# Graph attention and feed-forward kernel: unread matmuls, bias products and x turns re-placed in the first stage, score matmuls over 128 rows

**Profile.** How to read it: one execution, slowest core, us unless ns; L and a number is a source line. 1 busy time by engine, 2 the same in 40 slices (tenths; PEclk the granted TensorE clock), 3 DMA queues, 4 the chain that set the end, 5 groups by cost and what they waited for, 6 DMA issues and landing times.

```text
span 2041.6 us, 26937 instructions
## 1 busy us (share of the span) xinstructions
PE 1885.4 (92%) x8883; PEld 1500.9 (74%) x8961; DVE 1253.4 (61%) x3744; ACT 1031.9 (51%) x2542; POOL 830.0 (41%) x1003
## 2 busy tenths in 40 slices
PE   5777769999999999999999999999999999999996
PEld 3545447777777778777778777777777778888885
DVE  4234355556565777666574867566565877676666
ACT  3243335565565565565565565564565564344431
POOL 4101121344353543444353543443453534455454
PEclk7555559999999999999999999999999999999998
DMA  5000000000000000000000000100000000000001
GB/s 204 30 27 16 16 0 1 0 17 1 6 1 1 16 22 26 25 13 1 6 1 1 16 22 27 37 1 1 6 1 1 11 11 16 6 1 1 0 1 42
DMA packets 31017, 32.28 MB, mean 16 GB/s; under 512 B 1288, under 2 KB 29216, under 8 KB 30880
## 3 DMA queue, kind: packets, MB, share of 16 engines
q1 hardware_dynamic: 29328, 27.27, 4.0%
q10 hardware_dynamic: 1424, 3.28, 0.4%
q0 software_dynamic: 128, 0.02, 0.0%
HBM read 22.17 MB, written 8.39 MB: 15 GB/s over the span
## 4 chain that ended last, share of the span: by engine, by line
PE 71%; ACT 18%; issue 5%; DVE 4%; DMA 1%; POOL 0%; ACTq 0%; POOLq 0%; DVEq 0%
PE bank L846 24%; ACT w L547 7%; PE bank L773 7%; PE bank L689 7%; PE bank L691 6%; PE bank L690 6%; PE bank L810 4%; PE bank L761 3%; PE bank L749 2%; PE bank L730 2%; ACT w L573 2%; ACT L573 2%; PE bank L819 2%; ACT L590 2%; PE bank L737 1%
## 5 line engine op out<-in xcount | busy, mean ns | idle before, releaser
L846 PE MATMUL bank<-w,gelu 128*128 128x256 f32 x3072 | 736.6, 383 | 1.2 <-DVE xs L1141 1.0
L846 PEld LDWEIGHTS bank<-w,gelu 128*128 128x128 f32 x3072 | 565.1, 190 | 103.2 <-issue 30.2
L590 ACT ACTIVATE gelu<-bank,bias 128x512 f32<-128x512 f32 x384 | 266.1, 693 | 555.8 <-PE bank L691 555.1
L689 PE MATMUL bank<-nT_hi,w_hi 128*128 128x512 f32 x768 | 364.7, 475 | 13.2 <-ACT gelu L590 11.8
L691 PE MATMUL bank<-nT_hi,w_lo 128*128 128x512 f32 x768 | 303.6, 395 | 0.0
L690 PE MATMUL bank<-nT_lo,w_hi 128*128 128x512 f32 x768 | 303.5, 395 | 0.0
L404 POOL TENSOR_TENSOR xin<-xin,heads_out 128x256 f32<-128x256 f32 (+1 forms) x52 | 45.6, 876 | 533.0 <-DVE heads_out L1059 533.0
L396 POOL TENSOR_TENSOR rstd_n<-vareps_n,half_neg 128x4 f32<-128x4 f32 x96 | 97.4, 1014 | 341.9 <-DVE vareps_n L1072 341.9
L773 PEld LDWEIGHTS bank<-xh,hT 128*128 128x128 f32 x1024 | 153.9, 224 | 77.0 <-DVE hT L1049 42.3
L547 ACT ACTIVATE w<-w,top,edged 128x128 f32<-128x128 f32 x512 | 204.0, 485 | 0.0
L773 PE MATMUL bank<-xh,hT 128*128 128x34 f32 x1024 | 158.0, 305 | 44.8 <-DVE hT L1049 29.6
(11 more groups left out here) (115 smaller groups left out, 2556.8 us busy)
## 6 DMA issues: line engine op xcount, KB each, us to landing
xin<-in_x_dram SPq DMA_DIRECT2D x16, 512.0 KB, 4.4
out_dram<-xs SPq DMA_DIRECT2D x16, 512.0 KB, 2.8
adj_in<-in_adj_dram SPq DMA_DIRECT2D x16, 256.0 KB, 2.9
xs<-in_L_gnn_W_dram SPq DMA_DIRECT2D x6, 512.0 KB, 10.3
w<-in_L_gnn_W_dram SPq DMA_DIRECT2D x3, 1024.0 KB, 8.6
attw<-in_L_gnn_attn_w_dram ACTq DMA_DIRECT2D x1, 768.0 KB, 9.4
gamma<-in_L_gnn_g_dram ACTq DMA_DIRECT2D x2, 384.0 KB, 12.4
shift<-in_L_gnn_beta_dram ACTq DMA_DIRECT2D x2, 384.0 KB, 13.1
```

The costliest lines, as they stand in the source:

```text
L590: act.activation(gelu[:, e % RG, :], up_bank[f % 2][:, :], ACT.Gelu, bias=bias1[:, l * FT + f:l * FT + f + 1]).then_inc(s_g, 1)
L689: pe.matmul(dst, a_hi, b_hi, start=first, stop=False)
L846: mm = pe.matmul(half(down_bank[g], g), gelu[:, e % RG, c], w2[:, l, f, :], start=f == 0 and g % 2 == 0, stop=f == FT - 1 and g % 2 == 1)
```

**Timings so far.**

- time, median of 3 runs: 2040.41 us (2039.27 to 2042.3)
- profiled execution, own time: 2043.31 us
- profiled execution, span: 2041.6 us, 26937 instructions
- busy: PE 1885.4 us (92%), DVE 1253.4 (61%), ACT 1031.9 (51%), POOL 830.0 (41%)
- chain that ended last: PE 71%, ACT 18%, issue 5%, DVE 4%, DMA 1%
- PE busy in tenths of 40 slices: 5777769999999999999999999999999999999996
- granted clock of PE, same slices: 7555559999999999999999999999999999999998

**Computes.**

```python
def heads(x, A, W_proj, W_att, b_att):               # L0: 8 heads of 32 features
    xh = (x @ W_proj).reshape(B, N, H, k).transpose(0, 2, 1, 3)
    a_src = einsum('bhnk,hk->bhn', xh, W_att[:, :k])
    a_dst = einsum('bhnk,hk->bhn', xh, W_att[:, k:])
    s = leaky_relu(a_src[:, :, :, None] + a_dst[:, :, None, :] + b_att[None, :, None, None], 0.2)
    att = softmax(where((A > 0)[:, None], s, -1e30), axis=-1)
    return relu(einsum('bhij,bhjk->bhik', att, xh)).transpose(0, 2, 1, 3).reshape(B, N, H * k)

def layers(x, A):                                     # L1: 3 layers
    mask = A + eye(n) > 0
    for l in range(3):
        s = (x @ attn_w[l, :d])[:, :, None] + (x @ attn_w[l, d:])[:, None, :] + attn_b[l]
        attn = softmax(where(mask, leaky_relu(s, 0.2), -inf), axis=-1)
        h = layernorm(x + attn @ x, g1[l], beta1[l])
        ff = gelu(h @ W1[l] + b1[l]) @ W2[l] + b2[l]
        x = layernorm(h + ff, g2[l], beta2[l])
    return x

x = layernorm(x + heads(x, adj, ...))
return layernorm(x + layers(x, adj))
```

**Modification.** Five things. (1) `keep_warm` puts matmuls whose result nobody reads (identity by identity, 512 columns) between the transposes of a head and its products: one in a slot with weight blocks, three in the others. (2) The bias products of W1 with beta, 16 in a row at the end of the slot, are issued two per step, in the same place. (3) The x of the next group is turned, projected and its row values are made two steps sooner in the slot, and the first two scores of the next slot are issued at the end of the slot. (4) The matmuls of the scores have 128 rows: the selector and the row tiles are 128 high (zeros where nothing was), and the edge mask and its identity are float32r where they were bf16. (5) The output of the sums for source and destination that nobody reads is a ring of four buffers (was eight), with a wait for it.

```diff
@@ -126,8 +126,9 @@
         prep_col = sb("prep_col", [P, 1])
         ident = sb("ident", [P, P])
         ident_b = sb("ident_b", [P, P], BF16)
+        ident_r = sb("ident_r", [P, P], F32R)
         off_diag = sb("off_diag", [P, P], BF16)
-        KR = 32 + H
+        KR = P
         sel = sb("sel", [KR, H], F32R)
         half_neg = sb("half_neg", [P, G])
@@ -135,7 +136,7 @@
         xin = sb("xin", [P, RX, G, D])
         xs = sb("xs", [P, RS, G, D])
         adj_in = sb("adj_in", [P, G, N], I32)
-        edge0 = sb("edge0", [P, RE0, G, N], BF16)
+        edge0 = sb("edge0", [P, RE0, G, N], F32R)
         edge1 = sb("edge1", [P, RE1, G, N], BF16)
         nT_hi, nT_lo = (sb(f"nT_{p}", [P, KD, NG], F32R) for p in ("hi", "lo"))
         gelu = sb("gelu", [P, RG, NG])
@@ -157,8 +158,8 @@
         sd = sb("sd", [P, 2, 2 * G])
-        sd_waste = sb("sd_waste", [P, 2 * G, D], BF16)
-        rows1 = sb("rows1", [32 + G, P], F32R)
+        sd_waste = sb("sd_waste", [P, 4, D], BF16)
+        rows1 = sb("rows1", [KR, P], F32R)
         w1 = sb("w1", [P, NG])
         pT = sb("pT", [P, NG])
         neg_max1 = sb("neg_max1", [P, G])
@@ -387,7 +388,7 @@
                 pool.wait_ge(s_edge0, k + 1)
                 if k >= RE1:
                     pool.wait_ge(s_z, rank[k - RE1, L - 1] + 1)
-                pool.tensor_tensor(edge1[:, k % RE1, :, :], edge0[:, k % RE0, :, :],
+                pool.tensor_tensor(edge1[:, k % RE1, :, :], f32(edge0[:, k % RE0, :, :]),
                                    spread(off_diag[:, :].rearrange("p (o n) -> p o n", o=1), [P, G, N]),
                                    ALU.mult).then_inc(s_edge1, 1)
@@ -598,6 +599,9 @@
                 for f in range(FT):
                     if k is not None:
                         head_exp(k, f // 2, f)
+                    if xk < TEAM and f == 5:
+                        head_rows(xk)
+                    if k is not None:
                         if f % 2 and f < FT - 1:
                             head_leaky(k, f + 1)
                             head_leaky(k, f + 2)
@@ -609,12 +613,13 @@
                         for part in range(KD):
                             nT_part(*after, part)
                     if xk < TEAM:
-                        if f in (3, 4):
-                            xT_part(xk, f - 3)
-                        if f >= 4:
-                            xh_part(xk, f - 4)
-                        if f == 5:
-                            head_rows(xk)
+
+                        if f == 1:
+                            xT_part(xk, 0)
+                        if f == 3:
+                            xT_part(xk, 1)
+                        if 3 <= f < 7:
+                            xh_part(xk, f - 3)
                     if f == 5 and later:
                         exponential(*later)
                 if after:
@@ -695,15 +700,20 @@
             nr = NB + 2 * NK
             pe.transpose(T[:, 0:nr], rows_in, ident[0:nr, 0:nr]).then_inc(s_cols_ps, 1)
-            def weights_bias(b):
+            def weights_bias(b, f):
                 l, k = blocks[b]
-                pe.wait_ge(s_cols, 1)
-                pe.wait_ge(s_stage[b % RS], 16 * (b // RS + 1))
+                if f == 0:
+                    pe.wait_ge(s_cols, 1)
+                    pe.wait_ge(s_stage[b % RS], 16 * (b // RS + 1))
                 c = NB + NK + l * KD + k
-                for f in range(FT):
-                    mm = pe.matmul(U1[:, k * NB + l * FT + f:k * NB + l * FT + f + 1],
-                                   stage(b)[:, f * P:(f + 1) * P], cols[:, c:c + 1], start=True, stop=True)
-                mm.then_inc(s_bmm, 1)
+                pe.matmul(U1[:, k * NB + l * FT + f:k * NB + l * FT + f + 1],
+                          stage(b)[:, f * P:(f + 1) * P], cols[:, c:c + 1], start=True, stop=True).then_inc(s_bmm, 1)
+
+            def keep_warm(bank_, n):
+
+                for _ in range(n):
+                    pe.matmul(bank_[:, :], ident_r[:, :],
+                              spread(ident_r[:, :].rearrange("p (o n) -> p o n", o=1), [P, G, P]), start=True, stop=True)
             def turn_x(k, part, turned):
@@ -744,7 +754,7 @@
                     pe.wait_ge(s_xb_free, 3 * k + 3)
                     pe.wait_ge(s_edge0, k + 1)
                 bank_ = score_bank(k, h)
-                pe.matmul(bank_[:, :], ident_b[:, :], edge0[:, k % RE0, :, :].rearrange("p g n -> p (g n)"),
+                pe.matmul(bank_[:, :], ident_r[:, :], edge0[:, k % RE0, :, :].rearrange("p g n -> p (g n)"),
                           start=True, stop=False)
                 pe.matmul(bank_[:, :], spread(sel[:, h:h + 1], [KR, P]), rows0[:, :], start=False, stop=True)\
                   .then_inc(s_hz, 1)
@@ -784,10 +794,9 @@
                 pe.wait_ge(s_edge1, k + 1)
                 pe.matmul(T[:, :], ident_b[:, :], edge1[:, k % RE1, :, :].rearrange("p g n -> p (g n)"),
                           start=True, stop=False)
-                K = 32 + G
                 for g in range(G):
                     c = slice(g * P, (g + 1) * P)
-                    mm = pe.matmul(T[:, c], spread(sel[0:K, g:g + 1], [K, P]), rows1[:, :],
+                    mm = pe.matmul(T[:, c], spread(sel[:, g:g + 1], [KR, P]), rows1[:, :],
                                    start=False, stop=g == G - 1)
                 mm.then_inc(s_z, 1)
@@ -849,18 +858,34 @@
             def first_slot(j):
                 k, xk, after, later = early_of(j, 1), either(j, 0, 0), unit(j + 1), unit(j + 2)
+                spare = T if j < -2 else U1
+                if k is None:
+                    for b in weight_blocks(j):
+                        for f in range(FT):
+                            weights_bias(b, f)
                 for f in range(FT):
                     if k is not None:
                         if f == 0:
-                            for h in range(4):
-                                wait(pe, s_hw, k * H + h - 1)
+                            for h in (2, 3):
+                                pe.wait_ge(s_hw, k * H + h - 1)
                                 head_scores(k, h)
+                            if j == -2:
+                                pe.wait_ge(s_bias, 1)
                         turn_head(k, f, 0)
+                        for b in weight_blocks(j):
+                            weights_bias(b, f)
+                        if not after or f < 6:
+                            keep_warm(spare, 1 if weight_blocks(j) else 3)
                         head_sum(k, f // 2, EARLY[f // 2], f % 2, (k + 1) * G)
+                        if xk < TEAM and f == 1:
+                            turn_x(xk, 0, 0)
                         if f in (1, 3):
                             for h in (f + 3, f + 4):
-                                wait(pe, s_hw, k * H + h - 1)
+                                pe.wait_ge(s_hw, k * H + h - 1)
                                 head_scores(k, h)
+                    elif f == 1:
+                        pe.wait_ge(s_wp_ready, 1)
+                        turn_x(xk, 0, 0)
                     if f == 0 and after:
                         pe.wait_ge(s_xb_free, 3 * TEAM)
                         aggregate(*after)
@@ -871,17 +896,19 @@
                     if after and f >= 5:
                         if f == 5:
                             pe.wait_ge(s_src, TEAM * G)
-                            pe.wait_ge(s_bias, 1)
                         up(*after, f - 5)
                     if xk < TEAM:
-                        if f in (3, 4):
-                            if xk == 0 and f == 3:
-                                pe.wait_ge(s_wp_ready, 1)
-                            turn_x(xk, f - 3, 0)
-                        if f >= 4:
-                            project(xk, f - 4, 0)
-                        if f == 5:
+                        if f == 2:
+                            turn_x(xk, 1, 0)
+                        if 2 <= f < 6:
+                            project(xk, f - 2, 0)
+                        if f == 4:
                             dst_rows(xk)
+                        if f == 7:
+
+                            for h in (0, 1):
+                                wait(pe, s_hw, xk * H + h - 1)
+                                head_scores(xk, h)
                     elif f == 7:
                         for part in range(2):
                             turn_x(xk, part, TEAM * H)
@@ -898,8 +925,6 @@
                         if after:
                             pe.wait_ge(s_nT_lo, rank[after] * KD + KD)
                         turn_probs(*later)
-                for b in weight_blocks(j):
-                    weights_bias(b)
             def slot(j):
                 now, after, later = unit(j), unit(j + 1), unit(j + 2)
@@ -986,6 +1011,7 @@
             for first in (0, 32):
                 some = slice(first, first + H)
                 prep(dve.tensor_copy(sel[some, :], ident[some, some]))
+            dve.tensor_copy(ident_r[:, :], ident[:, :])
```

(9 more changed lines are left out.)

**Predicted.** PE with its waits bounds the first slots; 30 us of work, 3 to 5 of unread matmuls and 8 to 10 of waits make 43 instead of 68.5, four giving about 100, edges costing 3 to 5: 1945 us, range 1915 to 2000.

**Effect.**

| | before | after |
|---|---|---|
| time, median | 2039.94 us (2039.27 to 2042.3) | 1960.14 us (1957.68 to 1962.6) |
| profiled execution, own time | 2043.31 us | 1962.6 us |
| span of it | 2041.6 us | 1960.9 us |

What follows compares the result with a forecast made beforehand.

Steps and rivals of the forecast that it cites:

- Four slots give about 100 us: Four first slots with heads, about 38 to 306 us: each about 43 us instead of 68.5, about 100 us together.
- the forecast's own sign of a slower end: First stage, clock staying low: three unread matmuls overfill each gap by about 1 us in two slots; about 2058 us, slower 0.10.
- dearer by 3 to 5 us: Main part: float32r edges may cost 3 to 5 us, its PE work otherwise unchanged.
- Unread matmuls raise PE's busy share to nine tenths and with it the clock: First stage: unread matmuls fill PE's waits for the copy, 26 us over 28 heads; busy share about nine tenths, clock rises.
- partly closed: First-stage slots: earlier scores partly close waits for exponentials, the copy and the slot's start, leaving 8 to 10 us.
- A slot of 43 us: Each first-stage slot: PE work, unhidden unread matmuls and remaining waits come to about 43 us instead of 68.5.
- 3 to 5 us beyond the gaps: Each first-stage slot: unread matmuls that the gap doesn't hide add 3 to 5 us.
- the 30 forecast: Each first-stage slot: 51 us of PE work, shorter by a factor of about 1.7 at the higher clock, is 30 us.
- 8 to 10 us of waits a slot: Each first-stage slot: waits for exponentials, the copy and the slot's start, partly closed by earlier scores, leave 8 to 10 us.

**Why the prediction was right in its time and wrong in its reasons.**

The kernel was forecast at 1945 us and took 1960, in the range. That it came so near is luck: two misses of opposite sign make it up. The first stage (the slots with heads ahead of the main part) was to give 100 us and gave 50; the main part was to cost 3 to 5 us and gave 31.

**The main cause of the outcome is two parts of the change: the 128 rows of the score matmuls and the earlier places of x and the first scores.** With the 128 rows alone the kernel before took 1998.4 us, with the earlier places alone 2014.6: 41.5 and 26.8 us of the 80. By the start of the second unit's feed-forward the earlier places were worth 30 us and the rows 15, of the 50 that the change gave there; the 31 behind it are the rows'. With the unread matmuls alone it took 2044.0, slower by 0.13% (0.04 to 0.23%).

The four slots with heads, us and granted clock, each from its first transposes to those of the next slot and the fourth to its end:

| kernel | first | second | third | fourth |
|---|---|---|---|---|
| before | 68.9, 0.52 | 68.6, 0.52 | 69.2, 0.52 | 70.9, 0.62 |
| changed | 49.1, 0.60 | 50.6, 0.74 | 51.1, 0.77 | 77.0, 0.59 |
| changed, no unread matmuls | 45.2, 0.69 | 51.8, 0.63 | 56.9, 0.62 | 68.9, 0.62 |
| changed, many more unread matmuls | 42.3, 1.00 | 49.7, 0.93 | 48.2, 0.96 | 63.0, 0.76 |
| before with 128 rows alone | 64.3, 0.58 | 65.6, 0.58 | 64.2, 0.61 | 69.8, 0.61 |
| before with the unread matmuls alone | 69.0, 0.55 | 69.6, 0.52 | 69.2, 0.55 | 70.8, 0.64 |
| before with the earlier places alone | 55.4, 0.62 | 57.0, 0.65 | 57.8, 0.59 | 69.4, 0.62 |

**"Four slots give about 100 us", 25 each: wrong for all four, and most for the fourth.** The forecast read one slot and took it four times. Three slots gave 18 to 20 us, and the fourth, which holds the first feed-forward and attention beside its heads, lost 6. Without the unread matmuls it took 68.9 us instead of 77.0: the forecast's own sign of a slower end, three unread matmuls that overfill each gap at a low clock, came true there.

**Main part, "dearer by 3 to 5 us": wrong.** The forecast looked at the type of the edges and passed over the rows. From the second unit on (a unit is one layer of one group; the mark is ScalarE's copy `nT_hi` of its normed rows) the main part took 1654.5 us before, 1623.3 with the change, 1622.1 with 128 rows and bf16 edges and 1654.6 with the earlier places alone; so the rows made all of it, and the float32r edges gave none. The sign was in the profile before: the weight loads of the scores had idle time marked "issue", 20.5 us ahead of the 40-row loads and 16.1 ahead of the 36-row ones (400 to 1800 us), and 28.5 ahead of the loads of the down-projections, 19 of it right behind a 40-row load. With 128 rows the first two are gone and the third is 8.6. A 40-row load took 0.18 us and the same load with 128 rows 0.19 to 0.20; only its start differs, 0.23 us of idle time ahead of the 40-row load and 0.25 ahead of the next. The Trainium skill ("TensorE: Matmul & The Clock Gate", section "LDWEIGHTS (loading the stationary operand)") says that a load's time follows its columns and not its rows, with which these durations agree; its section "What happens when you issue a matmul" says that loads are pulled ahead of running matmuls under conditions on row groups or a background buffer. Here float32r loads of 128 rows overlap the matmul ahead of them and those of 36 and 40 rows between them don't; the bf16 load of the edges' identity kept its idle time ahead with either row count (18.0 and 17.9 us). Which of these conditions fails no run tells.

**Unread matmuls raise PE's busy share to nine tenths and with it the clock: wrong as the first stage's cause.** The changed kernel takes the same time without them (1959.9 us without, 1960.1 with). Put alone into the kernel before, they filled the wait for the copy (29.6 us down to 4.6), but the clock rose only from 0.53 to 0.55 and the time not at all: the wait ahead of the transposes, 38.8 us for the exponentials, was as long as before. Nor does the busy share tell the clock here: in the changed kernel's first slot PE was busy 43.7 of 49.1 us, the nine tenths that were asked for, at a clock of 0.60, and with many more unread matmuls 38.7 of 42.3 us at 1.00. The forecast filled the shorter of two waits. That the wait for the exponentials is what holds the clock down is argued: with many more unread matmuls, ahead of the transposes as well as behind them, the clock was 0.95 up to the first unit, but the two places were not run apart. In the changed kernel the unread matmuls did raise the clock a little (0.64 to 0.69 up to the first unit's copy), and the 6 us that came of it were gone by the second unit's: between the two the changed kernel took 61.4 us at a clock of 0.68, without the unread matmuls 52.6 us at 0.80.

**The earlier places as a detail of "partly closed" waits: mis-sized.** They were worth 27 us alone and 24 to 31 us when they were undone in the changed kernel (by its second unit and by the medians). The old order is a lockstep of PE and ScalarE, to be read in the ACT timeline of the kernel before (start, us, what; idle before):

```profile
144.52 0.39 ACT L526 ACTIVATE xh<-bank 128x256 f32<-128x256 f32 x1 [3.83 <-PE bank L730]
144.80 0.17 ACT L527 ACTIVATE srcs<-bank 128x8 f32<-128x8 f32 x1
146.90 0.68 ACT L521 ACTIVATE rows<-bank,batt 8x512 fp32r<-8x512 f32 x1 [1.93 <-PE bank L737]
147.48 1.63 ACT L547 ACTIVATE w<-w,top,edged 128x128 f32<-128x128 f32 x4
155.01 0.38 ACT L526 ACTIVATE xh<-bank 128x256 f32<-128x256 f32 x1 [5.89 <-PE bank L730]
155.29 0.17 ACT L527 ACTIVATE srcs<-bank 128x8 f32<-128x8 f32 x1
155.34 1.64 ACT L547 ACTIVATE w<-w,top,edged 128x128 f32<-128x128 f32 x4
```

and in PE's of the same stretch:

```profile
151.13 1.92 PE L773 MATMUL bank<-xh,hT 128*128 128x34 f32 x8 [0.79 <-DVE hT L1049]
152.86 2.11 PE L730 MATMUL bank<-wp,xT 128*128 128x264 f32 x4
157.13 1.08 PE L761 MATMUL bank<-ident,w 128*128 128x128 f32 x4 [2.16 <-ACT w L547]
```

ScalarE's next exponential (L547) stands behind its copy of the projection (L526), and that waits up to 5.89 us for PE's projection of the same step; PE then waits 2.16 us for the exponential. In the new order the copy comes a step behind its projection. With the new places alone:

```profile
130.66 2.09 ACT L537 ACTIVATE w<-bank,srcs 128x128 f32<-128x128 f32 x8
132.66 0.36 ACT L526 ACTIVATE xh<-bank 128x256 f32<-128x256 f32 x1
132.93 0.15 ACT L527 ACTIVATE srcs<-bank 128x8 f32<-128x8 f32 x1
132.98 1.63 ACT L547 ACTIVATE w<-w,top,edged 128x128 f32<-128x128 f32 x4
```

No idle time stands ahead of this copy. Not every copy is free of it, but in sum ScalarE's wait ahead of the copies, from 33 to 280 us, is a quarter of what it was; before and with the new places alone (us in total, times, longest us):

```profile
ACT xh L526 <- PE bank L730: 50.3, 12, 5.9
ACT xh L526 <- PE bank L733: 12.2, 7, 4.1
```

PE's wait for exponentials in 33 to 304 us fell from 38.8 to 12.6 us; its wait for ScalarE ahead of the scores rose from 5.2 to 12.3, and the wait for the copy of the transposed head, which the unread matmuls aim at, stayed (29.6 and 31.6 us). In the first three slots, with the same 490 matmul records, PE was idle for 40.2 us instead of 55.5 and busy for 130.0 instead of 151.1, at a clock of 0.62 instead of 0.52: so the clock does pay, and 21 of the 36 us that the places gave there are PE's work made shorter, but it was the order that raised it. The run moved x and the first scores together; what each gave is not known.

**A slot of 43 us: reached once, and by another sum.** With many more unread matmuls the kernel took 1942.7 us, and its first slot 42.3 us at a clock of 1.00; the second and third took 49.7 and 48.2 at 0.93 and 0.96. Some 60 unread matmuls a slot stood in these three, 18 to 20 us of PE's time, part of it in gaps, where the forecast had one to three a head and 3 to 5 us beyond the gaps; PE's own work, some 21 to 22 us, was less than the 30 forecast. The term "8 to 10 us of waits a slot" is near what is left in the second and third (7.8 us of PE idle each). In the second 6.1 us of it are one wait for ScalarE ahead of a score, which the chain of waits follows back to VectorE's sums and its work on the weights' low part.

**What stays open.** The two main parts, each alone, sum to 68 us by the medians, which leaves some 12 of the 80, and to 78 of 81 by the profiled executions, which leaves 3. For that rest there are the bias products in pieces, the float32r edges and what the parts do together. The bias products stood in a row of 6.63 us at the end of a slot before, ahead of the work on the weights' low part; that their spreading pays is argued, and was not run alone. The kernel with all of the change but the earlier places took 1990.9 us (1987.4 to 2000.3), 7.5 less than with 128 rows alone, which is within its spread.

**What to carry to other kernels.**

Where the queue for weight loads shows idle time "issue" ahead of a load of few rows and again behind it, look at its row count: filling it to 128 with zeros cost no time here and took 32 us off the 47 units behind the first, at the full clock. Before matmuls are put into waits to raise the clock, look which wait is the longest and whose order makes it: here ScalarE's order held PE, and the earlier places, with one step of slack between PE's projection and its copy, gave 27 us, where the unread matmuls alone gave none. A gain read in one slot holds for the slots like it: the fourth, which holds other work, gave none. Run each part of a combined change alone: a forecast of the sum came out near for reasons that didn't hold.

**What the runs showed of the hardware that was not expected.**

A float32r weight load of 40 rows takes as long as one of 128 (0.18 and 0.19 us) but does not overlap the matmul ahead of it: 0.23 us of idle time ahead of it and 0.25 ahead of the next load, and 20.5 us in all ahead of the 89 such loads from 400 to 1800 us, where the same loads with 128 rows had none in the run with the rows alone. And a clock that is higher early need not be so later: the changed kernel with its unread matmuls was ahead by 6 us at the first unit and behind by 2.8 at the second, where it was at 0.68 and the one without at 0.80.
